# A two-layer adaLN network on one core: another order of work ahead of the state-space scan

**Profile.** One profiled execution on the slowest core, in us unless ns is written; L12 is line 12 of the kernel. 1 busy time (PEld: TensorE's weight loads), 2 busy tenths in 40 slices (PEclk: granted clock), 3 DMA queues, 4 the chain that ended last, 5 costly groups with the idle time before them and its releaser, 6 DMA issues.

```text
span 538.0 us, 10393 instructions
## 1 busy us (share of the span) xinstructions
PE 450.8 (84%) x3156; PEld 272.8 (51%) x3156; DVE 396.4 (74%) x1322; ACT 281.1 (52%) x525; POOL 236.1 (44%) x334
## 2 busy tenths in 40 slices
PE   3689658897799899989997899999999997488990
PEld 3646446676674344434432444544545454387990
DVE  4689656889856588868899689889799826455544
ACT  1656797665245444453542468768678664122330
POOL 4220016999730178766753124215147346122660
PEclk9978789999989999989998699999999979789996
DMA  8990000000000533165572002313436201113115
GB/s 349 365 388 25 1 0 2 2 1 1 1 8 1 129 106 93 51 166 161 164 194 40 3 3 62 92 32 93 120 114 215 83 12 40 37 30 92 52 45 166
DMA packets 31470, 47.58 MB, mean 88 GB/s; under 512 B 3708, under 2 KB 21436, under 8 KB 30508
## 3 DMA queue, kind: packets, MB, share of 16 engines
q1 hardware_dynamic: 29448, 43.99, 26.8%
q0 software_dynamic: 1248, 2.59, 1.5%
q10 hardware_dynamic: 720, 0.34, 0.3%
HBM read 27.59 MB, written 19.12 MB: 87 GB/s over the span
## 4 chain that ended last, share of the span: by engine, by line
PE 49%; DVE 20%; issue 10%; ACT 7%; POOL 6%; DMA 5%; SPq 3%; DVEq 0%; POOLq 0%; ACTq 0%
PE ps L1954 6%; DVE arena L1308 4%; PE ps L1890 3%; PE ps L1838 3%; PE ps L2060 3%; PE ps L1892 3%; PE ps L1827 3%; PE ps L1862 3%; PE ps L1940 3%; PE ps L1665 3%; PE ps L2069 2%; DVE st L475 2%; PE ps L1753 2%; DMA arena<-expert_weights 2%; PE ps L1935 1%
## 5 line engine op out<-in xcount | busy, mean ns | idle before, releaser
L1308 DVE CUSTOM_DVE_ANT_0 arena<-ps,const 128x512 bf16<-128x512 f32 (+3 forms) x256 | 110.7, 485 | 6.9 <-PE ps L1862 6.3
L862 ACT ACTIVATE arena<-ps 128x256 f32<-128x256 f32 (+3 forms) x128 | 85.2, 703 | 37.6 <-PE ps L1940 37.0
L592 POOL TENSOR_TENSOR arena<-arena 128x512 f32<-128x512 f32 x32 | 45.7, 1427 | 59.5 <-DVE arena L1277 59.4
L1862 PE MATMUL ps<-arena 48*128 48x128 bf16 (+3 forms) x256 | 51.6, 310 | 8.4 <-DVE arena L1308 6.2
L1954 PE MATMUL ps<-arena 128*32 128x512 f32 (+3 forms) x512 | 50.9, 462 | 0.4 <-ACT arena L862 0.4
L1940 PE MATMUL ps<-arena 51*128 51x128 bf16 (+3 forms) x256 | 48.8, 309 | 0.0
L1935 PE MATMUL ps<-bconst 64*128 64x64 bf16 x512 | 42.9, 195 | 1.5 <-DMA arena<-arena 1.3
L1862 PEld LDWEIGHTS ps<-arena 48*128 48x128 bf16 x256 | 17.1, 95 | 53.0 <-DVE arena L1308 30.7
L889 ACT ACTIVATE arena<-arena 128x512 f32<-128x512 f32 x32 | 20.1, 629 | 42.4 <-DVE arena L1277 41.7
L1890 PE MATMUL ps<-arena,moe 128*128 128x512 f32 x64 | 34.9, 627 | 5.5 <-DVE arena L1260 5.4
L1088 DVE SCALAR_TENSOR_TENSOR arena<-ps,mixw,arena 128x511 f32<-128x511 f32 (+2 forms) x48 | 33.1, 738 | 6.1 <-ACT arena L740 6.1
(11 more groups left out here) (268 smaller groups left out, 1077.6 us busy)
## 6 DMA issues: line engine op xcount, KB each, us to landing
slots_x<-arena SPq DMA_DIRECT2D x1, 8910.0 KB, 39.3
arena<-expert_weights SPq DMA_DIRECT2D x32, 256.0 KB, 3.9
qk_parts<-arena SPq DMA_DIRECT2D x48, 128.0 KB, 2.4
arena<-qk_parts SPq DMA_DIRECT2D x52, 96.0 KB, 2.3
arena<-moe_in SPq DMA_DIRECT2D x4, 1025.0 KB, 5.0
moe<-moe_in SPq DMA_DIRECT2D x1, 1936.0 KB, 14.1
arena<-slots_x SPq DMA_DIRECT2D x18, 66.0 KB, 1.8
arena<-qk_parts SPq DMA_DIRECT2D x4, 288.0 KB, 5.7
```

The costliest lines, as they stand in the source:

```text
L592: pool.tensor_tensor(yacc[:, ts], yacc[:, ts], pr[:, i % 2, :], ALU.add).then_inc(sem("yacc"), 1)
L862: act.activation(pt[:, u % 4, :, 0:n], ps[:, 4 + 2 * k:6 + 2 * k, 0:n], ACT.Exp, scale=ATT_SCALE).then_inc(sem("probs"), 1)
L1308: v.tensor_tensor_reduce(out=junk[:, done % 2, 0:n], in0=ps[:, k, col:col + n], in1=w["mask"][:, (3 - qt) * P:4 * P], scale=1.0, scalar=3 ...
L1862: mm = pe.matmul(ps[:, k, col:col + n], qaug[lo:lo + KR, b % 2, 2 * g + j // 2, qt * P:(qt + 1) * P], kaug[lo:lo + KR, b % 2, 2 * g + j // ...
```

**Old kernel.**

| what | value |
| --- | --- |
| median of 3 runs | 541.97 us (540.9 to 545.82) |
| profiled execution | 539.82 us, span 538.0 us |
| busy over the span | PE 84%, DVE 74%, ACT 52%, POOL 44% |
| mean granted TensorE clock | 0.934 |
| 24 to 34 us | PE busy 5.54, DVE 8.69, ACT 2.59 us, granted clock 0.66 |
| 50 to 62 us | PE busy 7.50, DVE 8.70, ACT 9.82 us, granted clock 0.78 |
| 62 to 74 us | PE busy 9.41, DVE 10.32, ACT 9.24 us, granted clock 0.78 |
| 88 to 150 us (scan) | PE busy 52.22, DVE 53.33, ACT 34.49, POOL 52.73 us, clock 0.97 |

**Computes.**

```python
mod = (_silu(L0_c) @ L0_wmod).reshape(4, 6, 1, -1)          # the same for L1
sa, ca, ga, sb, cb, gb = (mod[:, 0], ..., mod[:, 5])
ga = (2 * (ga >= 0) - 1) * jnp.maximum(jnp.abs(ga), 0.25)   # gb too
h = _layernorm(x) * (1 + ca) + sa
# mixer(h):
xn = (h - mu) * rsqrt(var + EPS) * norm_w + norm_b
zxbcdt = xn @ in_proj_w.T
z = zxbcdt[..., :256]; xBC = zxbcdt[..., 256:768]
dt = softplus(zxbcdt[..., -4:] + dt_bias)
xBC = silu(causal_conv(xBC, taps=4) + conv_b)
xs, Bm, Cm = xBC[..., :256], xBC[..., 256:384], xBC[..., 384:]
a = dt * -exp(A_log)
# chunks of 128: L = exp(segsum(a)); Y_diag, states, Y_off
y = (Y_diag + Y_off + D * xs) * silu(z)
x = x + ga * (rms(y) @ out_proj_w.T + h)
```

**Change tried.** It reorders instructions on four engines and adds no arithmetic to speak of. (1) The modulation products go layer by layer into two banks, and the small operations on them are split by layer; ScalarE copies the rows of sequences 0 and 1 between normalizing sequences 2 and 3. (2) TensorE projects sequence 0 before it transposes sequence 1. (3) The step sizes are formed within sequence 1, ahead of the z products, and softplus starts half a sequence earlier on VectorE; its Exp stands after the z silus of sequence 0. (4) The third piece of `to_tokens` is done later than the other two. (5) `decays(0)` and `decays(1)` stand ahead of the last silus, and VectorE waits for `eact` two steps later.

```diff
--- before.py
+++ after.py
@@ -482,8 +482,8 @@
...
             pool.wait_ge(sem("ln_moments"), NT * k + TPB * (b + 1))
-            if k == 0:
-                pool.tensor_scalar(nmean[:, ts], mv[:, k, ts, 0], -1.0, None, ALU.mult)
+            if k == 0 and b >= 2:
+                pool.tensor_scalar(nmean[:, ts], mv[:, k, ts, 0], -1.0, None, ALU.mult).then_inc(sem("nmean"), 1)
             pool.tensor_scalar(rs[:, k, ts], mv[:, k, ts, 1], EPS, None, ALU.add).then_inc(sem("ln_var"), 1)
@@ -698,18 +698,31 @@
...
-            for b in range(2, B):
-                act.wait_ge(sem("ln_rstd"), b + 1)
+            def center(b):
+                act.wait_ge(sem("nmean"), b - 1)
                 for t in range(TPB * b, TPB * (b + 1)):
...
                         .then_inc(sem("h_centered"), 1)
+            def normalize(b):
+                act.wait_ge(sem("ln_rstd"), b + 1)
                 for t in range(TPB * b, TPB * (b + 1)):
...
                         .then_inc(sem("h_normed"), 1)
-            for b in range(B):
+            def mod0_rows(b):
                 act.wait_ge(sem("mod0_ps"), b + 1)
                 act.activation(mod0[:, b, :], ps[:, 1 + b, 0:384], ACT.Identity).then_inc(sem("mod0"), 1)
+            center(2)
+            normalize(2)
+            mod0_rows(0)
+            mod0_rows(1)
+            center(3)
+            mod0_rows(2)
+            normalize(3)
+            mod0_rows(3)
             for b in range(B):
@@ -721,10 +734,9 @@
...
             mixer_in(0)
-            mixer_in(1)
-            def to_tokens(b):
-                for c in range(3):
+            def to_tokens(b, pieces=range(3)):
+                for c in pieces:
                     m = 3 * b + c
@@ -745,30 +757,48 @@
...
+            def decays(t):
+                k = t % 2
+                if t >= 2:
+                    act.wait_ge(sem("seg_ps"), t - 1)
+                for hh in range(HEADS):
+                    act.activation(ua[:, k, hh, :], w["tri"], ACT.Identity, scale=av[:, t, hh:hh + 1])\
+                        .then_inc(sem("ua"), 1)
             for b in range(B + 1):
...
                     if b == 0 and c0 == 0:
+                        mixer_in(1)
+                    elif b == 0:
                         mixer_in(2)
                         mixer_in(3)
+                    if b == 3 and c0 == 0:
+                        to_tokens(0, (2,))
+                    elif b == 4 and c0 == 2:
+                        to_tokens(1, (2,))
+                        act.wait_ge(sem("decay_in"), 1)
+                        act.wait_ge(sem("xbc_silu"), 14)
+                        decays(0)
+                        decays(1)
                     for c in (c0, c0 + 1):
...
                             silu(b - 1, c)
-                    if b == 2 and c0 == 0:
-                        act.wait_ge(sem("dt_nabs"), 1)
-                        act.activation(dtv[:, 2, :, :], dtv[:, 1, :, :], ACT.Exp).then_inc(sem("dt_exp"), 1)
-                        act.activation(eA[:, :], w["A_log"], ACT.Exp).then_inc(sem("dt_exp"), 1)
                 if b >= 1:
...
                                        ACT.Silu).then_inc(sem("sz"), 1)
+                if b == 1:
+                    act.wait_ge(sem("dt_nabs"), 1)
+                    act.activation(dtv[:, 2, :, :], dtv[:, 1, :, :], ACT.Exp).then_inc(sem("dt_exp"), 1)
+                    act.activation(eA[:, :], w["A_log"], ACT.Exp).then_inc(sem("dt_exp"), 1)
                 if 2 <= b < B:
-                    to_tokens(b - 2)
+                    to_tokens(b - 2, (0, 1))
             act.wait_ge(sem("decay_in"), 1)
@@ -779,23 +809,13 @@
...
-            def decays(t):
-                k = t % 2
-                if t >= 2:
-                    act.wait_ge(sem("seg_ps"), t - 1)
-                for hh in range(HEADS):
-                    act.activation(ua[:, k, hh, :], w["tri"], ACT.Identity, scale=av[:, t, hh:hh + 1])\
-                        .then_inc(sem("ua"), 1)
-            decays(0)
             act.wait_ge(sem("small_ps"), 2)
...
                     t, k = i, i % 2
-                    if t + 1 < NT:
+                    if 2 <= t + 1 < NT:
                         decays(t + 1)
@@ -985,10 +1005,6 @@
...
                     ln_moments(v, 0, b - 1)
-            ln_apply(v, 0, x, h, 0)
-            ln_apply(v, 0, x, h, 1)
-            v.wait_ge(sem("modT_ps"), 1)
             n = [0]
@@ -996,15 +1012,22 @@
...
-            step(v.tensor_copy(modT[:, :, :, :].rearrange("p c l b -> p (c l b)"), ps[:, 0, 0:48]))
-            g = modT[:, 2:6:3].rearrange("p i l b -> p i (l b)")
-            step(v.tensor_scalar(guard_tmp[:, 0], g, 0.0, -0.5, ALU.is_ge, ALU.add))
-            step(v.scalar_tensor_tensor(out=guard_tmp[:, 1], in0=g, scalar=-1.0, in1=g, op0=ALU.mult, op1=ALU.max))
-            step(v.scalar_tensor_tensor(out=g, in0=guard_tmp[:, 1], scalar=0.25, in1=guard_tmp[:, 0], op0=ALU.max,
-                                        op1=ALU.mult))
-            v.tensor_scalar(g, g, 2.0, None, ALU.mult).then_inc(sem("modT"), 1)
-            v.tensor_scalar(modT[:, 1:5:3], modT[:, 1:5:3], 1.0, None, ALU.add).then_inc(sem("modT"), 1)
+            def modulation(l):
+                v.wait_ge(sem("modT_ps"), l + 1)
+                step(v.tensor_copy(modT[:, :, l, :], ps[:, 7 * l, 0:24].rearrange("p (c b) -> p c b", b=B)))
+                g = modT[:, 2:6:3, l, :]
+                sign, size = guard_tmp[:, 0, :, B * l:B * (l + 1)], guard_tmp[:, 1, :, B * l:B * (l + 1)]
+                step(v.tensor_scalar(sign, g, 0.0, -0.5, ALU.is_ge, ALU.add))
+                step(v.scalar_tensor_tensor(out=size, in0=g, scalar=-1.0, in1=g, op0=ALU.mult, op1=ALU.max))
+                step(v.scalar_tensor_tensor(out=g, in0=size, scalar=0.25, in1=sign, op0=ALU.max, op1=ALU.mult))
+                v.tensor_scalar(g, g, 2.0, None, ALU.mult).then_inc(sem("modT"), 1)
+                v.tensor_scalar(modT[:, 1:5:3, l, :], modT[:, 1:5:3, l, :], 1.0, None, ALU.add).then_inc(sem("modT"), 1)
+            ln_apply(v, 0, x, h, 0)
+            modulation(0)
+            ln_apply(v, 0, x, h, 1)
+            modulation(1)
             for i in range(B + 4):
@@ -1046,7 +1069,7 @@
...
                 yield
-                for _ in range(6):
+                for _ in range(8):
                     yield
@@ -1089,7 +1112,7 @@
...
                                 .then_inc(sem("conv_tap" if s < TAPS - 1 else "conv"), 1)
-                            if b >= 2:
+                            if (b, c0) >= (1, 2):
                                 next(steps, None)
@@ -1100,9 +1123,10 @@
...
-            v.wait_ge(sem("eact"), 1)
             for i in range(NT + 3):
...
+                if i == 2:
+                    v.wait_ge(sem("eact"), 1)
                 if i < NT:
@@ -1610,12 +1634,12 @@
...
             pe.wait_ge(sem("siluc"), 1)
-            for c in range(6):
-                for layer in range(2):
-                    mm = pe.matmul(ps[:, 0, (2 * c + layer) * B:(2 * c + layer + 1) * B],
+            for layer in range(2):
+                for c in range(6):
+                    mm = pe.matmul(ps[:, 7 * layer, c * B:(c + 1) * B],
                                    w[f"wmod{layer}"][:, c * D:(c + 1) * D], siluc[:, layer * B:(layer + 1) * B],
                                    start=True, stop=True)
-            mm.then_inc(sem("modT_ps"), 1)
+                mm.then_inc(sem("modT_ps"), 1)
@@ -1624,6 +1648,7 @@
...
                 mm.then_inc(sem("mod0_ps"), 1)
+            pe.wait_ge(sem("modT"), 4)
             for b in range(B):
@@ -1643,10 +1668,9 @@
...
             transposes(1, 0)
-            transposes(1, 1)
-            def to_tokens(b):
-                for c in range(3):
+            def to_tokens(b, pieces=range(3)):
+                for c in pieces:
                     m = 3 * b + c
@@ -1665,33 +1689,47 @@
...
-            for b in range(B + 1):
-                if b < B:
-                    channels(b, 0)
-                    channels(b, 1)
-                if b == 0:
-                    transposes(1, 2)
-                    transposes(1, 3)
-                if b >= 1:
-                    for i in range(2):
-                        if b >= 2:
-                            pe.wait_ge(sem("sz"), 2 * (b - 2) + i + 1)
-                        for j in range(2):
-                            t = TPB * (b - 1) + 2 * i + j
-                            mm = pe.matmul(ps[:, 4 + i, j * DI:(j + 1) * DI], hT[:, t * P:(t + 1) * P],
-                                           w["in_proj"][:, 0:DI], start=True, stop=True)
-                        mm.then_inc(sem("z_ps"), 1)
-                if b < B:
-                    channels(b, 2)
-                    channels(b, 3)
-                if b == 1:
-                    pe.wait_ge(sem("hT"), B)
-                    for t in range(NT):
-                        mm = pe.matmul(ps[:, 7, t * HEADS:(t + 1) * HEADS], hT[:, t * P:(t + 1) * P],
```

(43 more changed lines are left out.)

**Effect.** The edit saved 1.0% of the run time.

| | kernel before | changed kernel |
| --- | --- | --- |
| first comparison, median (range) | 542.65 us (540.9 to 545.82) | 537.18 us (534.94 to 538.46) |
| second comparison, median (range) | 541.33 us (538.68 to 544.09) | 537.14 us (531.92 to 540.22) |
| ratio, 95% interval | | 0.9897 (0.985 to 0.9944), then 0.9906 (0.9866 to 0.9946) |
| profiled execution, its span | 539.82, 538.0 us | 538.46, 536.5 us |
| mean granted clock | 0.934 | 0.927 |

The change is worth 4.2 to 5.5 us of the medians, about 1%. So the spans must not be subtracted; the traces tell where time went, stage by stage.

What follows compares the result with a forecast made beforehand. Ahead of the scan the limit passes from engine to engine, with VectorE's convolution setting the pace in the taps. Taps ending some 4.5 us earlier plus 1.5 to 2 us after them gave 6.2 us: 541.97 - 6.2 = 535.8 us, range 532.5 to 539.5.

Steps and rivals of the forecast that it cites:

- Modulation rows first: Ahead of the scan: copying modulation rows first starts VectorE 3 us earlier, 2 us counted; projecting before second transposes adds 1 us.
- The third piece of the transposes back to tokens moved out of the way: Convolution taps: moving this piece removes VectorE's 3.53 us standstill, where a projection queued behind the third transposes; 3.5 us gained.
- A charge of 2 us of new idle time: Sequences 1 and 2: step sizes ahead of two projections, and Exp with its table load ahead of taps, cost 2 us.
- Decays ahead of the last silus: Between taps and scan: two silus and both decay groups go ahead, partly while VectorE is busy, saving 1.5 to 2 us.
- All behind the scan's start keeps its length: From the scan on: its rhythm and everything behind it only shift in time and keep their length.
- strongest counter-case: Ahead of the scan: nearly full ScalarE delays its last taps, lower clock lasts longer; gain eaten, 2 us added, 544 us.

**Why the prediction was right, and where it was off.**

The forecast was 541.97 - 6.2 = 535.8 us within 532.5 to 539.5 us; the changed kernel took 537.18 us, and 537.14 us in a second comparison, 1.03% and 0.94% faster. Both intervals of the ratio reach to either side of 1%, so whether it is over 1% faster is not settled. The main cause is what was forecast: VectorE, which applies the convolution's taps ahead of the scan, starts 3.0 us earlier and no longer waits 3.53 us for a projection that stood in TensorE's list behind a transpose piece. So the scan starts earlier: by the traces its first exponential starts at 69.5 and 72.5 us in the changed kernel, against 79.3 and 78.9 us before.

- *Modulation rows first, 3 us at VectorE's start, of which 2 us last, and 1 us more from projecting before the second transposes.* Right: VectorE starts on the rows at 15.06 instead of 18.36 us, and on the first tap at 30.32 instead of 33.30 us, 3.0 us earlier. Neither part was undone alone.
- *The third piece of the transposes back to tokens moved out of the way, 3.5 us.* Right in the mechanism. The 3.53 us wait is gone; with that piece alone put back, TensorE stands idle ahead of it for 4.04 us again (4.50 us before), VectorE waits for 1.49 us in the place of the 3.53 us, and the first exponential starts at 75.8 us. About 0.9 us of the 3.53 us, an estimate, was the lower clock that fell in the same place: there the piece took 1.09 us and a projection 0.9 us, and at full clock they take 0.63 and 0.5 us.
- *A charge of 2 us of new idle time, for step sizes and Exp standing further forward.* With it the forecast leaves some 4.6 us of idle time among the taps (6.1 - 3.5 + 2). It was too high by an amount that depends on the execution: 0.9 us in one trace and 3.4 us in the other, in which TensorE ran its projections for 6.8 us at half clock. The taps ended 7.8 and 4.6 us earlier, where 4.5 us was said.
- *Decays ahead of the last silus, 1.5 to 2 us.* Right in size: from the last tap to the first exponential it was 6.3 and 6.1 us, and is 4.3 us. But it is ScalarE that sets this time and not VectorE: it is busy for 28.0 of the 28.3 us ahead of the first exponential (27.3 us in the second trace, 23.6 and 23.7 us before), and the exponential comes 12.0 us after its last taps in each trace of the changed kernel.
- *All behind the scan's start keeps its length.* This is the step that failed. The scan did in the first pair of traces (58.8 and 58.9 us) and grew by 0.9 us in the second (58.9 to 59.8 us), with 3.4 us of half clock at its start. The stage from its last exponential to the first expert output product grew from 45.9 to 50.7 us in the first pair and from 45.7 to 50.7 us in the second, with TensorE at half clock there for 13.6 us instead of 6.8 us; TensorE's own busy time for the same products grew by 3.9 and 3.8 us of these 4.8 and 5.0. With 67 unread products added so that TensorE idles less there, the changed kernel's stage took 47.5 us at full clock throughout, and that of the kernel before 49.3 us with 3.4 us at half clock. So it is the clock and not a wait of the new order. In the whole program these two took 535.89 and 544.43 us, 8.5 us apart, not 4.2 to 5.5.

The total came out near the forecast in part by luck. In the traces two errors cancel: the start of the scan moved by 9.8 or 6.4 us where 6.2 was said, and the stage behind it lost about 5 us where nothing was said. Both traces of the changed kernel are those of the slowest execution of their comparison (538.46 us of four, 540.22 us of ten), so what the median execution gains and gives back is not known. The forecast's strongest counter-case named a full ScalarE and a lower clock for longer, 544 us. ScalarE did become full, but ahead of the scan the lower clock became shorter (10.2 and 13.6 us against 20.4 us), and it was longer behind it.

Not settled: why the first fall of the clock comes 1.7 us nearer to the scan's last exponential in the changed kernel. With only the step sizes and the Exp put back it came as late as in the kernel before, and the stage took 45.9 us. Moving the third piece alone, in the kernel before, was not tried. The last stage, 87.9 and 88.6 us in the two traces of the kernel before, was 90.5 us in that kernel too once the products were added, so 90.5 us comes without the change as well; whether the change makes it more frequent is not shown.

**What to carry to other kernels.**

Where an engine waits, look for the instruction that stands in another engine's list ahead of the one it needs, and ask what that one waits for itself: here a transpose piece that waited 4.5 us for its bank held up a projection, and VectorE stood still for 3.5 us. When such waits are gone, ask which engine is full next: here ScalarE, busy for 28.0 of 28.3 us. An earlier start of a stage is not the same gain at the end: before adding it to the forecast, look at the places behind it where TensorE waits, and allow for a few microseconds of half clock that may fall elsewhere. And where identical executions differ by 8 us, judge a stage by its start and end in two traces, not by one pair of spans.

**What the runs showed of the hardware.**

- TensorE's granted clock fell in stretches of 3.4, 6.8, 10.2 us and more, and identical instructions met it differently: ahead of the scan the changed kernel had 10.2 us of it in one trace and 13.6 us in another, and in that one 3.4 us more from 73.4 us on, just inside the scan. The Trainium skill, "TensorE: Matmul & The Clock Gate", section "What's actually happening", says that "the default state is throttled, and activity releases the throttle", and that the stretches over which the chip judges activity do not start anew with the kernel. The traces agree with the first: the fall behind the scan, at 145.8 us in the kernel before, came after 7.7 us in which TensorE was busy for 4.28 us. The second no run here tests; a fall at 39.3 us in one trace of the changed kernel, with none there in the other, fits it.
- The added products are not free even beside idle time: in the kernel before 67 products of 256 columns made the stage 3.4 us longer and the program about 4 us slower (544.43 against 540.43 us), although a half-clock stretch of 3.4 us went away.
- A table load took 1.28 us, and the next activation started at once: the load at 68.05 us, the next at 69.35 us. The Trainium skill, "ScalarE: Activation LUTs", section "What ACT_TABLE_LOAD costs", has the same 1283 ns and about 1380 ns of drain beside it; no such drain is seen in these rows.
